# Two-layer block, second layer: f16 halves for the output product and the down product

### Which function is being tuned?

```python
# attention: 16 query heads, 4 key/value heads of 128
attn = softmax(where(causal, q @ k.T / sqrt(128), -inf))
out = (attn @ v).transpose(0, 2, 1, 3).reshape(B, S, 16 * 128)
out = out * sigmoid(gate)
x = x + ga * (out @ w_o.T)                    # the output product, w_o: 256 x 2048
# feed-forward
h = silu(hn @ w_gate) * (hn @ w_up)           # 1,024 hidden columns
h_sparse = the two largest magnitudes of every four, the others 0   # the pruned rows
x = x + gb * (h_sparse @ w_down)              # the down product, w_down: 1024 x 256
```

### Which lines change?

Output weights and down weights are no longer loaded in place but in 12 parts of 128x512, each split into f16 halves by ACT and DVE, beside the 8 parts of the gate and up weights that were split already (`SPLIT_AT` says at which step). DVE writes the gated output to a float32 buffer, ACT takes its high half (`o_hi`) and POOL its low half (`o_lo`). The pruned rows are split by ACT and POOL (`hs`) and one DMA transpose turns both halves; for the last tile PE turns the float32 rows as before, and ACT and DVE split on the way out of PSUM (`hsT`). The last group of the output product moves from step 2 to step 3. Both products then take three f16 matmuls for each float32 one. Scales of powers of two are moved accordingly.

```diff
-SPLIT_AT = range(0, 16, 2)
+SPLIT_AT = (*range(-3, 12, 2), 12, 13, 15, 16, 18, 19, 20, 22, *range(24, 32, 2))
+WO_PARTS, GU_PARTS, FFN_PARTS = 8, 16, 20
...
     0: {"PE": [("wo", -1, 0), ("wo", -1, 1)], "A": [("sparse", -2, 1)], "B": [("shift", 0, 3)],
         "POOL": [("sum", 0, 3), ("tableC", 1)]},
-    1: {"PE": [("gate", 0, 0), ("wo", -1, 2)], "ACT": [("half", 0, 3)], "A": [("sparse", -2, 2)], "POOL": [("tableE", 1)]},
-    2: {"PE": [("wo", -1, 3), ("qp", 1, "k")], "ACT": [("gate", 0, 0)], "POOL": [("rest", 0, 3)], "SP": [("qk", 0, 3)]},
-    3: {"PE": [("hsT", -2, 0), ("hsT", -2, 1)], "ACT": [("square", 1, "k")], "A": [("att", -1), ("stats", "ln4", -1)],
-        "B": [("turn", 1, "k")], "POOL": [("scale", 1, "k")]},
-    4: {"PE": [("gate", 0, 1)], "ACT": [("hsT", -2, 0), ("hsT", -2, 1)], "B": [("norm", "ln4", -1), ("shift", 1, "k")],
-        "POOL": [("rstd", "ln4", -1), ("sum", 1, "k")]},
-    5: {"PE": [("qp", 1, 0), ("h4T", -1)], "ACT": [("gate", 0, 1), ("half", 1, "k")]},
+    1: {"PE": [("gate", 0, 0), ("wo", -1, 2)], "ACT": [("o_hi", -1, 3), ("half", 0, 3)], "A": [("sparse", -2, 2)],
+        "POOL": [("tableE", 1)]},
+    2: {"PE": [("qp", 1, "k")], "ACT": [("hs", -2), ("gate", 0, 0)], "POOL": [("o_lo", -1, 3), ("rest", 0, 3)], "SP": [("qk", 0, 3)]},
+    3: {"PE": [("wo", -1, 3), ("hsT", -2, 0), ("hsT", -2, 1)], "ACT": [("square", 1, "k")], "A": [("att", -1), ("stats", "ln4", -1)],
+        "B": [("turn", 1, "k")], "POOL": [("hs", -2), ("scale", 1, "k")]},
+    4: {"PE": [("gate", 0, 1)], "ACT": [("hsT", -2, 0), ("hsT", -2, 1)],
+        "A": [("hsT", -2, 0), ("hsT", -2, 1)], "B": [("norm", "ln4", -1), ("shift", 1, "k")],
+        "POOL": [("rstd", "ln4", -1), ("sum", 1, "k")], "SP": [("hs", -2)]},
+    5: {"PE": [("qp", 1, 0), ("h4T", -1)], "ACT": [("o_hi", 0, 0), ("gate", 0, 1), ("half", 1, "k")], "POOL": [("o_lo", 0, 0)]},
     6: {"PE": [("down", -2)], "ACT": [("square", 1, 0), ("h4T", -1)], "B": [("turn", 1, 0)],
...
-    9: {"PE": [("gate", 0, 2), ("gu", -1, 1)], "ACT": [("gu", -1, 0), ("square", 1, 1)], "A": [("stats", "ln3", 2), ("gu", -1, 0)],
-        "B": [("turn", 1, 1)], "POOL": [("rstd", "ln3", 2), ("rest", 1, 0), ("scale", 1, 1)],
+    9: {"PE": [("gate", 0, 2), ("gu", -1, 1)], "ACT": [("gu", -1, 0), ("o_hi", 0, 1), ("square", 1, 1)], "A": [("stats", "ln3", 2), ("gu", -1, 0)],
...
-    13: {"PE": [("gate", 0, 3), ("h3T", 2)], "A": [("gu", -1, 3)], "B": [("shift", 1, 2)], "POOL": [("sum", 1, 2)]},
+    13: {"PE": [("gate", 0, 3), ("h3T", 2)], "ACT": [("o_hi", 0, 2)], "A": [("gu", -1, 3)], "B": [("shift", 1, 2)], "POOL": [("o_lo", 0, 2), ("sum", 1, 2)]},
...
+                if {"hs": i == NT - 1, "hsT": i < NT - 1}.get(work[0]):
+                    continue
...
-P_SCALE, V_SCALE = 2.0 ** 14, 2.0 ** 2
+P_SCALE, V_SCALE = 2.0 ** 8, 1.0
+HS_SCALE = 2.0 ** 2
...
-        wo = r.take(HQ * D).rearrange("p (h n) -> p h n", h=HQ)
+        wo = r.take(HQ * D).bitcast(F16).rearrange("p (v h n) -> p v h n", v=2, h=HQ)
...
-        wdown = r.take(FF // P * D).rearrange("p (k n) -> p k n", k=FF // P)
+        wdown = r.take(FF // P * D).bitcast(F16).rearrange("p (v k n) -> p v k n", v=2, k=FF // P)
...
-        hsT = r.take(FF).rearrange("p (k t) -> p k t", k=FF // P)
+        hsT_words = r.take(FF)
+        hsT = hsT_words.bitcast(F16).rearrange("p (v k t) -> p v k t", v=2, k=FF // P)
+        hs_halves = tb.bitcast(F16).rearrange("p (v n) -> p v n", v=2)
...
+        ffn_staged = lambda n: v_row(3 if n % 2 else 2 if n < GU_PARTS else 5)
...
-        oT = r.take(HQ * P).rearrange("p (h t) -> p h t", h=HQ)
+        oT_words = r.take(HQ * P).rearrange("p (g n) -> p g n", g=4)
+        gate_of = lambda g: by_head(oT_words[:, g, :])
+        oT_of = lambda g: oT_words[:, g, :].bitcast(F16).rearrange("p (v h t) -> p v h t", v=2, h=4)
+        gated_words = lambda i: v_row(4 if i < 3 else 7) if i < 6 else wqkv[:, 8].rearrange(
+            "p v k n -> p (v k n)").bitcast(F32)[:, 0:512]
...
         def ffn_part(n):
-            w, k, half = n // 4, n // 2 % 2, n % 2
-            staged_g = ffn_staged[n % 2].rearrange("p (g j) -> p j g", j=4)
+            if n < WO_PARTS or n >= GU_PARTS:
+                to, at = (wo, 2 * n) if n < WO_PARTS else (wdown, 2 * (n - GU_PARTS))
+                return ffn_staged(n).rearrange("p (k n) -> p k n", k=2), [to[:, v, at:at + 2, :] for v in range(2)]
+            m = n - WO_PARTS
+            w, k, half = m // 4, m // 2 % 2, m % 2
+            staged_g = ffn_staged(n).rearrange("p (g j) -> p j g", j=4)
             return staged_g, [w_gu[:, w, v, k, :, half * P:(half + 1) * P] for v in range(2)]
...
-                    elif work[0] == "ffn" and work[1] + 2 < 8:
+                    elif work[0] == "ffn" and work[1] + 2 < FFN_PARTS:
                         load_ffn(work[1] + 2)
+                    elif work[0] == "hs":
+                        sp.wait_ge(hs_split, work[1] + 1)
+                        sp.dma_start_transpose(hsT.rearrange("p v k t -> p (v k) t"), hs_halves.rearrange("p v n -> p (v n)")
+                                               ).then_inc(hs_turned, 16)
...
-                        pe.wait_ge(loaded["wo"], 16)
+                        pe.wait_ge(ffn_split, WO_PARTS)
                     ps = bank(job) if g else claim(job)
-                    taken(pe, ("O", i, g))
-                    for h in range(4 * g, 4 * g + 4):
-                        last = mm(ps[:, 0:D], oT[:, h, :], wo[:, h, :], h == 0, h == HQ - 1)
+                    pe.wait_ge(o_split, 4 * i + g + 1)
+                    for h in range(4):
+                        for a, b in PAIRS:
+                            last = mm(ps[:, 0:D], oT_of(g)[:, a, h, :], wo[:, b, 4 * g + h, :], g + h == 0 and (a, b) == PAIRS[0],
+                                      g + h == 6 and (a, b) == PAIRS[-1])
...
-                    for g in range(2):
-                        taken(pe, ("hsT", i, g))
+                    if i == 0:
+                        pe.wait_ge(ffn_split, FFN_PARTS)
+                    if i + 1 < NT:
+                        pe.wait_ge(hs_turned, 16 * (i + 1))
+                    else:
+                        for g in range(2):
+                            taken(pe, ("hsT", i, g))
                     ps = claim(work)
                     for m in range(FF // P):
-                        last = mm(ps[:, 0:D], hsT[:, m, :], wdown[:, m, :], m == 0, m == FF // P - 1)
+                        for a, b in PAIRS:
+                            last = mm(ps[:, 0:D], hsT[:, a, m, :], wdown[:, b, m, :], m == 0 and (a, b) == PAIRS[0],
+                                      m == FF // P - 1 and (a, b) == PAIRS[-1])
...
+                elif kind == "o_hi":
+                    g = rest[0]
+                    taken(eng, ("O", i, g))
+                    ac(oT_of(g)[:, 0], by_head(gated_words(i)), ACT.Copy).then_inc(o_hi, 1)
...
+                elif kind == "hs":
+                    eng.wait_ge(sparse_ready, sparse_no(i))
+                    ac(hs_halves[:, 0], sg, ACT.Copy).then_inc(hs_hi, 1)
...
-                cols = oT[:, 4 * g:4 * g + 4, :]
-                stt(cols, cols, 1.0, by_head(bank(job)), ALU.add, ALU.mult).then_inc(is_drained(job), 1)
+                if i == 6 and g == 0:
+                    landed(eng, ("qp", NT - 1, "k"))
+                eng.wait_ge(o_split, 4 * i + g)
+                stt(by_head(gated_words(i)), gate_of(g), 1.0, by_head(bank(job)), ALU.add, ALU.mult).then_inc(is_drained(job), 1)
...
+                elif kind == "hsT":
+                    g = rest[0]
+                    eng.wait_ge(hs_hi, i + g + 1)
+                    tt(hsT[:, 1, 4 * g:4 * g + 4, :], by_head(ps), hsT[:, 0, 4 * g:4 * g + 4, :], ALU.subtract).then_inc(is_drained(work), 1)
...
-                    stt(xtmp[:, :], ps[:, 0:D], 0.5 / W_SCALE ** 2, g_row[:, 1, D:2 * D], ALU.mult, ALU.mult).then_inc(is_drained(work), 1)
+                    stt(xtmp[:, :], ps[:, 0:D], 1.0 / (HS_SCALE * W_SCALE), g_row[:, 1, D:2 * D], ALU.mult, ALU.mult).then_inc(is_drained(work), 1)
...
+                elif kind == "o_lo":
+                    g = rest[0]
+                    eng.wait_ge(o_hi, 4 * i + g + 1)
+                    tt(oT_of(g)[:, 1], by_head(gated_words(i)), oT_of(g)[:, 0], ALU.subtract).then_inc(o_split, 1)
+                elif kind == "hs":
+                    eng.wait_ge(hs_hi, i + 1)
+                    tt(hs_halves[:, 1], sg, hs_halves[:, 0], ALU.subtract).then_inc(hs_split, 1)
```

More of the change, by code:

```diff
@@ L146 @@
     8: {"PE": [("qp", 1, 1), ("gu", -1, 0)], "ACT": [("half", 1, 0)], "SP": [("store", -2)]},
-    9: {"PE": [("gate", 0, 2), ("gu", -1, 1)], "ACT": [("gu", -1, 0), ("square", 1, 1)], "A": [("stats", "ln3", 2), ("gu", -1, 0)],
-        "B": [("turn", 1, 1)], "POOL": [("rstd", "ln3", 2), ("rest", 1, 0), ("scale", 1, 1)],
+    9: {"PE": [("gate", 0, 2), ("gu", -1, 1)], "ACT": [("gu", -1, 0), ("o_hi", 0, 1), ("square", 1, 1)], "A": [("stats", "ln3", 2), ("gu", -1, 0)],
```

(64 more changed lines are left out.)

### What does the profiler show before the change?

One profiled execution on the slowest core, in us unless ns is written; L12 is line 12 of the kernel. 1 busy time (PEld: TensorE's weight loads), 2 busy tenths in 40 slices (PEclk: granted clock), 3 DMA queues, 4 the chain that ended last, 5 costly groups with the idle time before them and its releaser, 6 DMA issues.

```text
span 759.1 us, 14805 instructions
## 1 busy us (share of the span) xinstructions
PE 658.7 (87%) x5082; PEld 473.3 (62%) x5082; DVE 562.9 (74%) x1210; ACT 448.4 (59%) x1213; POOL 308.1 (41%) x395
## 2 busy tenths in 40 slices
PE   5998997998773858689899899999999999999884
PEld 4555666697332547457567567767767776787663
DVE  4677775857355787879779779988888997987633
ACT  3774452333235666775785775866867677678311
POOL 2006775500575445537437437345523732310000
PEclk9998999799997979999999999999999999999997
DMA  9210801834129333333544554665657565665600
GB/s 321 78 53 31 306 1 53 274 116 146 35 65 224 84 92 67 71 67 81 98 88 95 100 93 98 127 114 97 135 106 121 124 132 121 146 142 131 113 7 8
DMA packets 220347, 82.67 MB, mean 109 GB/s; under 512 B 197265, under 2 KB 214517, under 8 KB 220272
## 3 DMA queue, kind: packets, MB, share of 16 engines
q1 hardware_dynamic: 218352, 78.61, 44.5%
q0 software_dynamic: 768, 2.06, 0.8%
q10 hardware_dynamic: 1152, 1.05, 0.4%
HBM read 29.30 MB, written 4.19 MB: 44 GB/s over the span
## 4 chain that ended last, share of the span: by engine, by line
PE 41%; DVE 18%; issue 11%; ACT 10%; DMA 9%; POOL 6%; SPq 3%; ACTq 0%; DVEq 0%; POOLq 0%
PE psum L647 39%; DMA arena<-arena 6%; ACT arena L1170 2%; DVE arena L1611 2%; DVE arena L1620 2%; DVE arena L1669 2%; SPq L615 2%; DVE arena L1346 1%; ACT arena L1181 1%; POOL arena L1906 1%; DVE arena L1628 1%; DMA x<-in_x 1%; ACT arena L1231 1%; SPq L594 1%; ACT consts L1202 1%
## 5 line engine op out<-in xcount | busy, mean ns | idle before, releaser
L647 PE MATMUL psum<-arena 128*128 128x128 f16 (+6 forms) x4598 | 610.7, 292 | 74.4 <-ACT arena L1170 14.4
L647 PEld LDWEIGHTS psum<-arena 128*128 128x128 f16 (+2 forms) x4598 | 418.2, 122 | 236.6 <-issue 76.9
L1181 ACT ACTIVATE arena<-arena 128x128 f16<-128x128 f32 (+7 forms) x128 | 99.5, 778 | 117.2 <-DVE arena L1616 91.3
L1620 DVE SCALAR_TENSOR_TENSOR arena<-arena 128x128 f16<-128x128 f32 (+7 forms) x128 | 114.1, 892 | 40.2 <-ACT arena L1181 38.9
L1611 DVE TENSOR_REDUCE arena<-psum 128x1 f32<-128x128 f32 (+7 forms) x128 | 95.0, 742 | 18.5 <-PE psum L647 18.4
L1170 ACT ACTIVATE arena<-psum,arena 128x128 f32<-128x128 f32 (+7 forms) x128 | 94.3, 736 | 11.7 <-DVE arena L1611 11.6
L1778 POOL TENSOR_SCALAR ln_t<-ln_mv 128x1 f32<-128x1 f32 (+1 forms) x28 | 7.6, 272 | 97.9 <-DVE ln_mv L1302 96.7
L1911 POOL TENSOR_TENSOR dtb<-arena,route 128x512 f16<-128x512 f32 x21 | 24.7, 1177 | 50.0 <-ACT route L1239 50.0
L1231 ACT ACTIVATE arena<-psum 128x128 f32<-128x128 f32 x160 | 41.6, 275 | 5.3 <-PE psum L647 5.3
L1906 POOL TENSOR_TENSOR arena<-arena 128x512 f32<-128x512 f32 x24 | 38.3, 1598 | 10.2 <-DVE arena L1669 9.6
L1780 POOL TENSOR_TENSOR arena<-arena,half_neg 128x4 f32<-128x4 f32 x40 | 41.1, 1027 | 3.3
(11 more groups left out here) (194 smaller groups left out, 813.9 us busy)
## 6 DMA issues: line engine op xcount, KB each, us to landing
arena<-in_W SPq DMA_DIRECT2D x16, 352.0 KB, 7.7
arena<-in_wqkv SPq DMA_DIRECT2D x20, 256.0 KB, 2.8
arena<-arena SPq DMA_TRANSPOSE x134, 3.2
arena<-in_W SPq DMA_DIRECT2D x8, 256.0 KB, 4.0
arena<-in_wo SPq DMA_DIRECT2D x1, 2048.0 KB, 10.9
arena<-in_wmod SPq DMA_DIRECT2D x3, 512.0 KB, 5.1
arena<-in_W_in SPq DMA_DIRECT2D x1, 1156.0 KB, 9.6
x<-in_x SPq DMA_DIRECT2D x2, 512.0 KB, 5.5
```

The costliest lines, as they stand in the source:

```text
L647: return nc.tensor.matmul(out, lhsT=lhsT, rhs=rhs, start=start, stop=stop)
L1181: ac(ph[:, n % 2, 0:keys(n)], pr[:, n % 2, 0:keys(n)], ACT.Copy, scale=rinv[:, n % 4:n % 4 + 1]).then_inc(p_hi, 1)
L1620: stt(ph[:, n % 2, keys(n):2 * keys(n)], pr[:, n % 2, 0:keys(n)], rinv[:, n % 4:n % 4 + 1], ph[:, n % 2, 0:keys(n)], ALU.mult, ALU.subtrac ...
```

### What were the times without the change?

| | before |
|---|---|
| time, median of 3 (range) | 763.05 us (761.25 to 767.74) |
| profiled execution, its own time | 760.94 us |
| its span | 759.1 us |
| granted PE clock, mean | 0.955 |
| PE busy | 658.7 us (87%) |
| PE weight load busy | 473.3 us (62%) |
| DVE busy | 562.9 us (74%) |
| ACT busy | 448.4 us (59%) |
| POOL busy | 308.1 us (41%) |
| chain that ended last | PE 41%, DVE 18%, issue 11%, ACT 10%, DMA 9% |

### What was expected?

PE was taken as the limit in the last tiles, with DVE nearly as busy early on. About 28 us of PE time, less 8 for early tiles and 5 for waits, gave 15 us and 748 us, between 735 and 760.

### Did it help?

The kernel now needs 3.3% more time.

| | before | after |
|---|---|---|
| time, median (range) | 763.3 us (761.3 to 767.7) | 790.2 us (787.4 to 792.0) |
| ratio after to before, 95% interval | | 1.033 (1.029 to 1.037) |
| profiled execution, its own time | 760.9 us | 790.4 us |
| its span | 759.1 us | 788.3 us |
| granted PE clock, mean | 0.955 | 0.939 |

The account below looks back on a forecast made before the run.

Parts of the forecast that it names:

- 28 less 8 less 5: Over eight attention tiles: about 28 us of PE time saved, less 8 for early tiles, less 5 for waits: 15 us.
- PE being the limit: In the last attention tiles PE was taken as busy throughout 650 to 700 us, while DVE had 14% to spare.
- POOL gains about 7 us, which it has free: Per attention tile, POOL takes on about 7 us more work, which was to fit in its idle time.
- The 12 added weight parts: In the early tiles, on the DVE and ACT chain: about 8 us each, by 0.62 us for a high half.
- Two new waits: ACT's pruned-row high half delays the next head's split; DVE waits a step longer for the last output group: 1 us a tile.
- The other side: If the loop from DVE over ACT to the DMA transpose sets the pace: 772 us; chance of slower 0.08.
- its own term of 2 us in each of 8 tiles: In that loop, the added splits and waits, 2 us a tile, come out in full while PE's gain becomes idle time.
- the transposes that leave PE: Transposes of the pruned rows no longer done on PE: up to 1.0 us saved in each of seven tiles.

### Why was the prediction wrong: PE's time was free, GpSimd's was not?

The forecast was 748 us, the kernel takes 790.2 (ratio 1.033, 1.029 to 1.037): a gain of 15 us was expected, 27 us were lost.

- **The main cause.** The low halves of the gated output and of the pruned rows, 32 subtractions of 128x512 and 7 of 128x1024 on GpSimd (POOL). With them cut to 8 columns, all waits kept, the kernel took 771.9 us instead of 790.2: 18 of the 27 us, or 16 by the ratios to the kernel before. They cost in two ways. They read SBUF, and operations of DVE (VectorE) with two SBUF inputs beside them are held up (the addition to x: 0.43 us alone, 1.90 us beside the subtraction, 0.43 us beside a memset in its place; all of DVE's stretching 25 us before, 45 after). And they take GpSimd's time in a queue that other work waits for. With memsets in their place, which read nothing, the time was 783.0 us, so reading is worth up to 7 us and the rest goes with GpSimd's time.
- **How it reaches the end.** DVE empties the single PSUM bank of the values after every four heads, and PE can't begin the values of the next four before. PE's wait for that drain was 13 us in the kernel before and 44 after. The low halves' reading acts there: with memsets, or with the low halves cut, the wait is 37 us. GpSimd's time acts elsewhere, in part as PE's wait for the low halves themselves (7.8 us, 2.6 with them cut). The other 24 us of longer drain waits are there without the low halves, some 9 of them with PE's cheaper products alone (22.8 us).
- **The step that failed: PE's saving was taken as time of the end, "28 less 8 less 5".** The price was right: the down product went from 3.51 to 2.62 us. Its worth was not. With PE's f16 products alone on the old kernel, nothing split or moved, the time was 759.6 us, 1.0% or some 8 us faster (0.3% to 1.8%), where 21 us had been taken off PE. In its profile PE was busy for 15 us less, and its waits for DVE in the tiles grew by 16 us. PE busy for 50 of 50 us was read as PE being the limit. But PE and DVE hand each other work every few microseconds, and DVE was busy for 86% of that stretch; a PE that is faster in one step waits for DVE in the next. The waits came with a lower clock, which the forecast put at nothing: the mean granted clock is 0.955 before, 0.948 with the cheap products alone and 0.939 after, an estimated 68, 79 and 96 us at the lower of the two levels.
- **"POOL gains about 7 us, which it has free" also failed.** The size was about right: four subtractions of 1.28 us and one of 2.38 make 7.5 us a tile. It was free by busy share (8.68 of 50 us), but not for DVE, nor in order: that queue puts rope tables ahead of a low half, and PE waited 7.4 us for low halves in the tiles. The forecast's price of nothing stands against 16 to 18 us.
- **The 12 added weight parts, put at about 8 us of the early tiles.** Right in size: cutting their splits alone gave 783.1 us, 7 us less; with the low halves cut too, 4 us by the ratios.
- **Two new waits, put at 1 us a tile.** Moving the last output group back to its old step, with low halves and weight parts cut, made no difference (767.9 us put back, 769.7 us not, intervals that overlap). ACT's pruned-row split ahead of a head's split was not tried alone.
- **The other side** was named as the loop from DVE over ACT to the DMA transpose, with 772 us and a small chance. By its own term of 2 us in each of 8 tiles it comes to 779 us, not 772. PE's gain was mostly idle, as it said. In that loop it was DVE that came late: the wait of ACT's high half of the probabilities for DVE grew from 91 to 112 us and its wait for the DMA transpose fell from 26 to 13, while the wait of DVE's low half for ACT fell from 39 to 28. What the account lacked was GpSimd's part in DVE's time.

By the ratios to the kernel before the runs stand in a row: 0.990 with the cheap products alone, 1.007 for the whole change with low halves and weight parts cut, 1.012 with the low halves alone cut, 1.033 for the whole change. The step from 0.990 to 1.007 is 1.7% or 13 us (an estimated 6 to 20 by the two intervals), where the forecast had a small gain: 7 us for the transposes that leave PE, less 5 for waits. It belongs to what remains of the change: ACT's high halves, the gated output's new buffer, the extra DMA transposes on the sync queue, the split of the last tile, and PE's own savings, which add to its waits. Some of it shows as clock (mean 0.942 against 0.948). These were not taken apart, and this stays open.

### What carries over to other kernels?

When two engines pass a single buffer back and forth, a full busy share of one is no proof that it is the limit: here 21 us of PE's work were worth 8. Before paying for splits and new waits, make the work cheaper in a probe without them, and see what the end gives back. And count work moved to GpSimd against VectorE too: look which VectorE operations with two SBUF inputs lie beside it, and whether VectorE stands in front of a buffer that TensorE needs.

### What did the runs show of the hardware?

- A GpSimd subtraction that reads SBUF held up a VectorE addition with two SBUF inputs until about its own end (1.90 instead of 0.43 us); a memset, which only writes, did not (0.43 us). It goes both ways: the same subtraction of 128x1024 took 2.12 us at its shortest and 2.84 us where it began beside a VectorE operation with two SBUF inputs. The duration in the profile includes the time held, so it looks like a slow operation and not like a wait.
- After each of two PE waits of 3.6 and 3.7 us the granted clock fell to its lower level, 1.2 GHz, for 3.4 us. Windows of PE alone in the kernel after (start:end, length, PE busy, clock, DMA share, GB/s), first right behind the two waits, then a stretch a little later:

```profile
563.70:567.00 3.30, 3.29 (x25) 0.59 0.90 190
634.80:638.20 3.40, 3.35 (x24) 0.51 0.94 200
640.00:645.00 5.00, 5.00 (x54) 1.00 1.23 192
```

The 27 matmuls that started at 634.85 took 3.87 us until the next one at 638.72, where the same matmuls took 2.31 us from 640.29 on: a wait for DVE of 3.7 us cost PE another 1.6 us. From tile 1's first drain to the last drain the mean clock was 0.99 before and 0.97 after.
